# Places of an x transfer, of a quarter product and of the loads between two stages in a kernel with LayerNorm, a masked product and a block-diagonal product

## The diff under test

The x transfer for `tile_b(p + 2)` is issued one addition earlier in GpSimd's order, and the addition of the mean term for C21 goes behind it and behind the C22 snapshot's addition. The sums of S4 on TensorE go behind the product C with B22 (P3). In the change of stages, mask pieces 6 and 7 are put into free parts of `sn` and `tr`, so that their loads, with W pieces 6 and 7 and the x transfer of `tile_a(0)`, are issued with the others and don't wait for masked pieces; two loads of SyncE (units 4 and 5, the residual of F 0 and F 1) wait in turn for VectorE's four masked pieces. GpSimd's `combine_3` of chunks 0 to 4 is one call behind its last mask.

```diff
--- before.py
+++ after.py
@@ -210,9 +210,13 @@
         S4v = S.ap().rearrange("p (g k t) -> p g k t", g=2, t=128)
 
 
-        fm_at = [(2, 0), (2, 1), (1, 0), (1, 1), (0, 0), (0, 1), (2, 0), (2, 1)]
+        fm_at = [(2, 0), (2, 1), (1, 0), (1, 1), (0, 0), (0, 1)]
 
         def fms(q):
+            if q == 6:
+                return sn.ap()[:, TS:3 * TS].bitcast(BF16)
+            if q == 7:
+                return tr.ap()[:, 4 * TS:6 * TS].bitcast(BF16)
             k, h = fm_at[q]
             at = (k * 2 + 1) * HC * HS + h * 2048
             return TT[:, at:at + 2048]
@@ -514,12 +518,12 @@
                 t.wait_ge(snap, snap_no["C12", p] + 1)
                 t.wait_ge(s3_op, p + 1)
                 run(A, place["b", p][0], "T3", False, False)
-                if p + 1 < NP:
-                    pair_sums(p + 1, "S4")
 
                 t.wait_ge(snap, snap_no["C22", p] + 1)
                 t.wait_ge(s_op, 3 * p + 3)
                 run(C, place["S4", p][0], "B22", False, True)
+                if p + 1 < NP:
+                    pair_sums(p + 1, "S4")
 
                 if p == 1:
                     t.wait_ge(fin, fin_no["F", 1])
@@ -1006,10 +1010,8 @@
                 g_.tensor_tensor(st(g, 4), st(g, 2), stt[:, 32:34], ALU.pow).then_inc(rs_set, 1)
 
             def mask_load(q):
-                if q == 6:
-                    g_.wait_ge(w_mask, 1)
-                elif q == 7:
-                    g_.wait_ge(w_mask_v, 1)
+                if q == 7:
+                    g_.wait_ge(a_ev, 32)
                 g_.dma_start(out=fms(q), in_=fm_in[q, :, :]).then_inc(fm_ld[q], 16)
 
             def w_load(q):
@@ -1075,23 +1077,22 @@
                 mask_load(q)
                 w_load(q)
             x_load(tile_b(0))
+            mask_load(6)
+            w_load(6)
+            w_load(7)
+            mask_load(7)
+            x_load(tile_a(0))
             root(0)
             add_prep(("Y", 0))
             add_prep(("Y", 1))
             mask(0)
-            mask_load(6)
-            w_load(6)
-            mask_load(7)
-            w_load(7)
-            x_load(tile_a(0))
             mask(2)
-            combine_3(0, 2)
             mask(4)
             root(1)
             add_prep(("Y", 2))
             add_prep(("Y", 3))
             mask(6)
-            combine_3(2, 4)
+            combine_3(0, 4)
             x_load(tile_b(1))
             x_load(tile_a(1))
             combine_3(4, 8)
@@ -1123,12 +1124,12 @@
                 add_prep(("C12", p))
                 add_prep(("C11", p))
                 add_snap(("C11", p))
-                add_prep(("C21", p))
                 add_gelu(("C21", p - 1))
                 add_snap(("C12", p))
-                add_snap(("C22", p))
                 if p + 2 < NP:
                     x_load(tile_b(p + 2))
+                add_snap(("C22", p))
+                add_prep(("C21", p))
             add_gelu(("C22", NP - 1))
             add_gelu(("C12", NP - 1))
             add_gelu(("C11", NP - 1))
@@ -1162,7 +1163,9 @@
                 u = units[n]
                 s = n % 6
                 i = unit_tile(u)
-                if n < 6:
+                if n in (4, 5):
+                    sy.wait_ge(w_mask_v, len(VECTOR_MASKS))
+                elif n < 6:
                     sy.wait_ge(a_ev, 32)
                 elif units[n - 6][0] == "Y":
                     sy.wait_ge(out_op, out_no["F", units[n - 6][1]])
```

## The computation

```python
xn = layernorm(x)                                    # x: (2, 4096, 4096) f32, no scale or bias
attn = einsum('ds,td->st', w1, w2) * sparse_mask     # (4096, 4096)
y = gelu(einsum('bds,st->bdt', xn, attn) + b2)       # exact gelu
sparse_W = W * mask                                  # block diagonal mask
out = x + y + einsum('bsh,oh->bso', xn, sparse_W)
```

## Where the time went without the edit

| | before |
|---|---|
| median of 3 runs | 1188.27 us (1181.88 to 1285.41) |
| profiled execution: its own time | 1187.19 us |
| profiled execution: span of the slowest core | 1185.6 us (all cores: 1171.2 to 1185.6) |
| TensorE matmul busy | 1080.4 us, 91% |
| VectorE busy | 691.1 us, 58% |
| ScalarE busy | 423.6 us, 36% |
| GpSimd busy | 558.5 us, 47% |
| mean granted TensorE clock of that core | 0.973 of full speed |

### Profiler output for the unedited kernel

How to read it: one execution, slowest core, us unless ns; L and a number is a source line. 1 busy time by engine, 2 the same in 40 slices (tenths; PEclk the granted TensorE clock), 3 DMA queues, 4 the chain that set the end, 5 groups by cost and what they waited for, 6 DMA issues and landing times.

```text
span 1185.6 us, 16270 instructions; the slowest of 8 cores (1171.2 to 1185.6 us)
## 1 busy us (share of the span) xinstructions
PE 1080.4 (91%) x5186; PEld 519.2 (44%) x5212; DVE 691.1 (58%) x592; ACT 423.6 (36%) x439; POOL 558.5 (47%) x555
## 2 busy tenths in 40 slices
PE   3769999999885798999998999999989989999997
PEld 1224444444432344445554444454545444444453
DVE  0003112226568776767767777777667776776771
ACT  0000000004233444444554554444455454444451
POOL 2111111131766655556545556565456555565553
PEclk9899999999987899999999999999999999999999
DMA  7999999999964566666666566566665656566641
GB/s 104 194 174 199 191 190 183 189 183 212 250 102 121 116 125 129 137 145 138 147 136 138 128 134 138 127 147 143 139 149 128 138 125 138 125 138 141 140 121 36
DMA packets 84899, 173.04 MB, mean 146 GB/s; under 512 B 8656, under 2 KB 56784, under 8 KB 82640
## 3 DMA queue, kind: packets, MB, share of 16 engines
q0 software_dynamic: 27920, 113.26, 53.4%
q1 hardware_dynamic: 56896, 58.75, 17.9%
HBM read 262.14 MB, written 16.78 MB: 235 GB/s over the span
## 4 chain that ended last, share of the span: by engine, by line
PE 41%; DMA 31%; issue 9%; POOL 7%; DVE 5%; ACT 4%; SPq 1%; POOLq 0%; DVEq 0%; ACTq 0%
PE ps L438 24%; PE ps L557 13%; DMA M<-x_in 9%; DMA out_t<-tr 9%; DMA M<-w_in 7%; DMA tr<-xres_in 3%; ACT M L845 3%; POOL tr L1053 2%; DMA AW<-W_in 2%; DVE S L675 2%; PE ps L344 2%; DVE M L709 1%; POOL tr L1043 1%; POOL tr L1062 1%; PE ps L419 1%
## 5 line engine op out<-in xcount | busy, mean ns | idle before, releaser
L438 PE MATMUL ps<-AW,M 128*128 128x512 bf16 x1920 | 443.6, 388 | 4.5 <-ACT sn L887 4.3
L438 PE MATMUL ps<-TT,M 128*128 128x512 bf16 x1440 | 319.2, 382 | 4.8 <-ACT sn L887 4.3
L675 DVE TENSOR_REDUCE S<-M 128x128 f32<-128x4096 f32 x64 | 282.7, 4418 | 57.8 <-ACT M L845 39.9
L438 PEld LDWEIGHTS ps<-AW,M 128*128 128x128 bf16 x1920 | 212.2, 115 | 213.5 <-issue 40.8
L1043 POOL TENSOR_TENSOR tr<-tr,pr 128x512 f32<-128x512 f32 x128 | 182.0, 1434 | 220.7 <-ACT pr L876 165.8
L845 ACT ACTIVATE M<-M 128x4096 f32<-128x4096 bf16 x36 | 130.4, 3623 | 309.8 <-PE ps L557 249.9
L438 PEld LDWEIGHTS ps<-TT,M 128*128 128x128 bf16 x1440 | 163.4, 114 | 155.8 <-issue 10.2
L557 PE MATMUL ps<-M 128*128 128x512 bf16 x815 | 181.5, 382 | 7.3 <-DMA M<-w_in 6.3
L893 ACT ACTIVATE tr<-tr 128x256 f32<-128x256 f32 (+1 forms) x124 | 52.1, 420 | 337.4 <-DVE tr L757 337.4
L609 DVE TENSOR_TENSOR AW<-ps,tr 128x512 bf16<-128x512 f32 x32 | 20.0, 684 | 206.1 <-PE ps L557 203.0
L1053 POOL TENSOR_TENSOR tr<-tr,sn 128x512 f32<-128x512 f32 x90 | 134.8, 1512 | 4.6
(11 more groups left out here) (62 smaller groups left out, 509.7 us busy)
## 6 DMA issues: line engine op xcount, KB each, us to landing
M<-x_in POOLq DMA_DIRECT2D x63, 1024.0 KB, 10.4
M<-w_in POOLq DMA_DIRECT2D x72, 512.0 KB, 22.3
tr<-b_in SPq DMA_DIRECT2D x120, 128.0 KB, 3.2
tr<-xres_in SPq DMA_DIRECT2D x120, 128.0 KB, 3.6
out_t<-tr SPq DMA_DIRECT2D x120, 128.0 KB, 2.9
tr<-sm_in SPq DMA_DIRECT2D x16, 512.0 KB, 13.2
TT<-fm_in POOLq DMA_DIRECT2D x8, 512.0 KB, 41.4
AW<-W_in POOLq DMA_DIRECT2D x8, 512.0 KB, 44.2
```

The source lines that it names most:

```text
L438: m = t.matmul(out[:, :], bchunk(blk, c), rhs(b_name, c), start=(first and c == 0), stop=(last and c == HC - 1), skip_group_check=True)
L675: v.tensor_reduce(S4v[:, i // 2 % 2, i % 2, :], xsq.rearrange("p (h k l) -> p k h l", h=8, l=4), AX.XY, ALU.add).then_inc(s_sum, 1)
```

## Measured

Change in run time: -3.1%.

The changed kernel takes 1148.12 us (1145.35 to 1152.37), the kernel before took 1188.27 us (1181.88 to 1285.41) in the runs shown above; the ratio is 0.9691, 95% interval 0.9618 to 0.9764, so 3.1% less. The median of before over all its four runs, 1234.12 us, includes two of about 1280 us, 8% above the other two, which are left out of the ratio. The forecast was 1161 us, 2.3% less.

The account below looks back on a forecast made before the run. The prediction took TensorE to bound the kernel. From 1188 us it took 26 us of waits in the pairs and 2 us of mask waits, summing to 1160 us; it predicted 1161 us, between 1148 and 1182.

Parts of the forecast that it names:

- a loop over two pairs: Pairs: the 34.3 us of waits before the S4 sums end a loop from GpSimd's additions to TensorE, which the change cuts twice.
- The step that failed: Pairs: 26 of the 34.3 us of waits before the S4 sums go, as some come back as waits for snapshots.
- The transfer was to start 2.5 us earlier: GpSimd in the pairs: the x transfer no longer stands behind the C21 mean term (1.27 us) nor the second snapshot addition.
- Some of the wait was to come back before P3: TensorE in the pairs: it stands before P3 for the C22 snapshot, 2.6 us behind the square's reduction.
- The two cuts: Pairs: earlier x transfer and P3 ahead of the S4 sums, together 3.9 us for each loop against a 2.3 us mean wait.
- 1.4 us for P3 ahead of the S4 sums: TensorE in the pairs: the C22 snapshot comes 2.6 us behind the square's reduction, where the S1 read came 4.0 us behind.
- 2 us of a wait of 10.0 us for masked pieces of W: F stage: only the two residual loads moved behind the masks make room, gaining 2 us of the 10.0 us.
- The feared way to no gain: Pairs: the x transfer holds GpSimd and P3 waits as long as the S4 sums did, so the time stays at 1182 us.

## Review

### Why the prediction was right in its direction and short in its amount

In a pair of row tiles TensorE makes seven products and, between them, the S4 sums: four small matmuls that sum x blocks. GpSimd issues the load of the x blocks of a later pair (the x transfer) between its own additions: of mean terms, one of them for the quarter product C21, and of snapshots, PSUM banks that ScalarE copied.

**The main cause.** The kernel is faster because TensorE hardly waits in the pairs any more: in the profiled executions the waits before the S4 sums went from 34.3 us to 3.7 us, and of a stretch of 700 us TensorE is idle for 3.7 us where it was for 33.6 us. Most of it comes from GpSimd issuing the x transfer earlier: with GpSimd's order alone the kernel took 0.9734 of the time before (0.9709 to 0.9758), with the whole change 0.9691 (0.9618 to 0.9764).

**The loop, rightly read.** The forecast said that the wait before the S4 sums is the end of a loop over two pairs (GpSimd's additions, x transfer, square, reduction, block sums, TensorE), that the change cuts this loop twice, and that most of the waits would go. Shortening it in steps at one place showed this. From the end of the pair's first snapshot addition to the issue of the transfer it is 5.09 us in the kernel before. With the transfer one addition earlier it is 4.05 us and the time is 0.9856 of before; with the C21 mean term moved behind the transfer it is 3.09 us and 0.9771; with both it is 1.86 us and 0.9734. The steps get smaller (1.4%, 0.9%, 0.4%, the last within the intervals), since TensorE's own work is reached: it was busy for 690 of 700 us at the last step.

**The step that failed: the forecast counted 26 of 34.3 us for the pairs, and this term was too small.** Measured it is 36.8 us: 30.6 us less before the S4 sums and 8.2 us less matmul time by the clock, with 2.0 us more before snapshots. Of the 10.8 us that it lacked, 8.2 us are the clock, which it put at nothing. Three sizes inside it missed:

- The transfer was to start 2.5 us earlier, by two additions of 1.27 and 1.2 us. Counted from the end of the first snapshot's addition it starts 3.2 us earlier, in the changed kernel and with GpSimd's order alone (5.09 to 1.86 us, medians). The missing part is the mean term for C21: moved alone it brought 2.0 us, not 1.27 us. It took 1.49 us on average, as some of its additions ran beside VectorE's block sums, and it waited another 0.45 us on average for the load of its slot of `tr` (0.78 us in a pair of the kernel before, 1.43 us in one of the kernel where only the x transfer had moved). The forecast took the duration of one instruction for its cost to what stands behind it.
- The waits cost more than their length, and the forecast left this out of the sum. Two places in the kernel before, each behind a wait of TensorE; the columns are busy us and instructions of PE, PEld, DVE, ACT and POOL, then the granted clock:

```profile
519.00:522.70 3.70, 1.71 (x11) 0.70 (x9) 3.20 (x3) 3.70 (x3) 3.70 (x2) 1.00 0.21 63
522.70:530.90 8.20, 8.20 (x37) 3.57 (x37) 5.68 (x3) 0.46 (x2) 3.98 (x5) 0.79 0.59 114
530.90:536.00 5.10, 5.10 (x32) 2.64 (x32) 2.95 (x7) 0.58 (x2) 2.82 (x4) 1.00 1.05 186
630.00:637.00 7.00, 6.86 (x39) 3.49 (x41) 5.75 (x3) 0.85 (x2) 5.65 (x6) 1.00 0.28 90
```

  Behind the wait of 2.00 us that ends at 522.4 us the granted clock is 0.79 over 8.2 us, a mix of its two levels (1.2 and 2.4 GHz): from 523.3 to 526.5 us it is 0.50, from 526.7 to 530.9 us it is 1.00. In the chain of waits of the kernel before, the 29 matmuls behind the S4 sums take 6.38 us, but six times they took longer:

```profile
411.65 7.53 PE ps L438 x29
...
467.98 8.07 PE ps L438 x29
...
522.85 8.07 PE ps L438 x29
550.17 6.38 PE ps L438 x29
...
870.97 8.10 PE ps L438 x29
...
952.86 8.07 PE ps L438 x29
...
1089.19 8.07 PE ps L438 x29
```

  Together that is 1.15 + 4 x 1.69 + 1.72 = 9.6 us. In the changed kernel the matmuls with x blocks against `AW` are busy 435.4 us where they were busy 443.6 us, with the same number of them. The Trainium skill (TensorE: Matmul & The Clock Gate, What's actually happening) says that the array's clock is gated down by default and let through by activity, with levels of 1.2 and 2.4 GHz; the rows from 400 us on agree, as all six slow places stand behind a wait (of 2.00 to 3.24 us).
- Some of the wait was to come back before P3, the product with weight block B22 that now stands ahead of the S4 sums, as it waits for ScalarE's snapshot of C22. It hardly did: TensorE waits 10.7 us for snapshots where it waited 8.7 us. With TensorE's order alone it did come back, with 31.5 us for snapshots, so this reading was right for that half and was made void by the earlier transfer.

**The two cuts were added; they overlap.** The forecast put 2.5 us for the earlier transfer and 1.4 us for P3 ahead of the S4 sums side by side against a mean wait of 2.3 us, though the first alone is more than that. Measured alone the order on GpSimd takes 2.66% off and the order on TensorE 1.64%, together they take 2.85%. The earlier transfer leaves little wait for TensorE's new order to hide: 0.9734 against 0.9715 is within the intervals (each against the kernel before, on two chips), so the second cut is not shown to add anything. It isn't shown to be useless either, for alone it has a clear gain.

**The change of stages** (loads of mask and W issued earlier, ahead of the pairs). The forecast gave it 2 us of a wait of 10.0 us for masked pieces of W, as the transfers are saturated and queued in order, whatever the time of their issue. The wait went to 7.2 us, the products with masked W ended at 339.0 us instead of 341.0 us, and alone the change had a ratio of 0.9987 (0.9963 to 1.0011), under what can be measured. The size agrees with the trace, and the DMA engines are 90% busy or more there up to 330 us; that the two residual loads made the room, and not the order of the others, was not tried alone.

**The feared way to no gain.** It was that the x transfer, ahead of the C22 addition, would hold GpSimd until the product that frees its blocks ends. In the changed kernel's timeline the transfer is issued 1.21 us behind the start of the addition ahead of it (591.52 against 590.31 us), with no wait between, as in all 27 pairs between 400 and 1100 us: the product was over by then.

**The time.** 1161 us was forecast (its terms add up to 1160) with a range of 1148 to 1182 us; 1148.12 us lies at its low edge. By the ratio of 0.9691 the 1188.27 us of before become 1151.6 us. The sum of the terms from the profiles of the two slowest cores: 30.6 us less before the S4 sums, 8.2 us less by the clock, 2.8 us less for the masks, 2.0 us more for snapshots and 0.7 us more before the group product, that is 38.9 us of the 41.8 us between the spans; of the rest of 2.9 us, 1.3 us are shorter waits for loads of the first stage, where `attn` is formed (13.2 to 11.9 us), which the change does not touch. The two profiles come from different cores, so what is left stays unexplained.

### What to carry to other kernels

When the bound engine waits again and again for the same producer, look for the loop that the wait closes and for the transfer in it, and list what the engine that issues this transfer must do first: an addition ahead of it costs its own time, which can be longer beside another engine's work, and whatever it waits for, here 2.0 us for an instruction of 1.27 us alone. Two cuts in one loop don't add up, as the gain ends where the bound engine is busy all the time; measure them alone and together before keeping both. And count the clock with the waits of TensorE: what stands behind a wait can run slower for microseconds.

### What the runs showed of the hardware

In the kernel before, behind a wait of TensorE of 2.00 us the granted clock was 0.79 over the next 8.2 us, and 29 matmuls took 8.07 us instead of 6.38 us; yet behind a wait of 2.95 us that ended at 630.1 us the clock stayed at 1.00 and they took 6.38 us. The length of the wait alone did not decide it. With waits of 1.70 us and less, as in the kernel with TensorE's new order alone, the granted clock was 1.00 in every stretch of 80 us from 480 us on.

An addition of 128 x 512 in float32 on GpSimd takes 1.27 to 1.28 us, and 2.1 us or more in some pairs. In the kernel before, 52 of these additions took over 1.5 us, and 49 of them ran for 0.2 us or more beside VectorE's bf16 block sum of line 717; of the 165 that took under 1.35 us only 2 did. That block sum took 1.97 us on average there. That the two slow each other is read from these traces; no run moved one alone to show it. The Trainium skill (GPSIMD Engine Reference, Elementwise — side-by-side cycle accounting) gives about 2.6 cycles per element for two inputs; at 1.2 GHz that makes an estimate of 1.1 us for 512 elements a partition, a little under what the trace has.
